# A two-layer token kernel whose last token rounds and first expert are put into one block of programs, with a new SBUF layout and other orders at the end

**Trace summary.** The page is one execution under the profiler, slowest core; times in us unless marked ns, Lnnn a source line. Parts: engine busy times, 40 slices in busy tenths (PEclk is TensorE's granted clock), DMA queues, the critical chain, the costliest instruction groups (busy, mean ns, idle before and its releaser), DMA issues.

```text
span 2094.5 us, 35357 instructions
## 1 busy us (share of the span) xinstructions
PE 1948.3 (93%) x11276; PEld 1682.3 (80%) x11277; DVE 984.8 (47%) x2254; ACT 739.7 (35%) x1709; POOL 784.4 (37%) x803
## 2 busy tenths in 40 slices
PE   3579999999999828999999999999999999999997
PEld 2468887787888617989889998999898898899986
DVE  3678999899998353342411242214224114221331
ACT  2235656655656343241411132113314114211231
POOL 0565676675674133250611143114305115201250
PEclk9589999999999858999999999999999999999999
DMA  6221343443443455150610033003305104301130
GB/s 197 97 87 54 139 163 117 139 158 118 155 142 117 146 173 156 50 178 19 189 50 30 30 120 115 30 30 120 107 20 171 59 30 150 97 13 47 53 107 11
DMA packets 152260, 208.68 MB, mean 100 GB/s; under 512 B 12830, under 2 KB 78622, under 8 KB 152197
## 3 DMA queue, kind: packets, MB, share of 16 engines
q1 hardware_dynamic: 111125, 114.14, 17.2%
q10 hardware_dynamic: 25344, 50.33, 6.7%
q0 software_dynamic: 15728, 43.38, 6.6%
HBM read 140.98 MB, written 68.37 MB: 100 GB/s over the span
## 4 chain that ended last, share of the span: by engine, by line
PE 61%; ACT 0%; issue 0%; DMA 0%; POOL 0%; POOLq 0%; DVEq 0%; ACTq 0%; DVE 0%
PE bank L1742 24%; PE bank L1750 23%; PE bank L1715 6%; PE bank L1695 6%; PE bank L1673 1%; PE bank L1704 1%; DMA tg<-t_d,idx_t 0%; PE bank L1679 0%; ACT w_hi L1606 0%; ACT w_hi L1607 0%; DMA slots<-slot_d 0%; POOLq L1447 0%; POOL out_dram L1485 0%; DVEq L1388 0%; ACT inT_hi L1592 0%
## 5 line engine op out<-in xcount | busy, mean ns | idle before, releaser
L1833 DVE SCALAR_TENSOR_TENSOR hT_lo<-bank,hT_hi 128x256 fp32r<-128x256 f32 x352 | 149.1, 424 | 656.8 <-ACT hT_hi L1637 656.8
L1637 ACT ACTIVATE hT_hi<-bank 128x256 fp32r<-128x256 f32 x352 | 135.1, 384 | 747.9 <-PE bank L1742 747.9
L1742 PE MATMUL bank<-inT_hi,w_lo 128*128 128x256 f32 x1408 | 398.5, 283 | 0.0
L1742 PE MATMUL bank<-inT_lo,w_hi 128*128 128x256 f32 x1408 | 398.3, 283 | 0.0
L1742 PE MATMUL bank<-inT_hi,w_hi 128*128 128x256 f32 x1408 | 396.8, 282 | 0.0
L1485 POOL DMA_INDIRECT out_dram<-ob,idx_x x46 | 46.5, 1010 | 637.1 <-DVE ob L1843 619.7
L1750 PE MATMUL bank<-w_hi,hT_hi 128*128 128x512 f32 x704 | 279.9, 398 | 0.0
L1742 PEld LDWEIGHTS bank<-inT_hi,w_hi 128*128 128x128 f32 x1408 | 269.0, 191 | 13.3
L1742 PEld LDWEIGHTS bank<-inT_lo,w_hi 128*128 128x128 f32 x1408 | 269.0, 191 | 12.0
L1750 PE MATMUL bank<-w_lo,hT_hi 128*128 128x512 f32 x704 | 277.7, 394 | 0.0
L1750 PE MATMUL bank<-w_hi,hT_lo 128*128 128x512 f32 x704 | 274.1, 389 | 0.0
(11 more groups left out here) (303 smaller groups left out, 3988.2 us busy)
## 6 DMA issues: line engine op xcount, KB each, us to landing
stage<-in_L_ffn_W_dram SPq DMA_DIRECT2D x256, 256.0 KB, 3.5
X<-in_x_dram SPq DMA_DIRECT2D x16, 1024.0 KB, 5.2
t_d<-tt ACTq DMA_DIRECT2D x16, 1024.0 KB
x_d<-x ACTq DMA_DIRECT2D x16, 1024.0 KB, 6.7
out_dram<-y ACTq DMA_DIRECT2D x16, 1024.0 KB, 8.4
xs<-in_x_dram SPq DMA_DIRECT2D x16, 768.0 KB
cw_a<-in_L_xattn_conv_w_dram SPq DMA_DIRECT2D x2, 1024.0 KB, 17.5
cw_b<-in_L_xattn_conv_w_dram SPq DMA_DIRECT2D x2, 1024.0 KB, 19.7
```

The source lines that it names most:

```text
L1637: act.activation(hT_hi[:, f % 4, :], hb[f % 4][:, 0:CN], ACT.Relu).then_inc(e_hh, 1)
L1742: last = pe.matmul(hb[f % 4][:, 0:CN], l[:, k, fs], r[:, k, :], start=(n == 0), stop=(n == 3 * KB - 1))
L1833: dve.scalar_tensor_tensor(out=hT_lo[:, f % 4, :], in0=hb[f % 4][:, 0:CN], scalar=0.0, in1=hT_hi[:, f % 4, :].bitcast(F32), op0=ALU.max, o ...
```

**Old kernel.**

| | us |
|---|---|
| time, median of 3 runs (range) | 2095.22 (2095.07 to 2097.52) |
| the profiled execution's own time | 2096.39 |
| its span | 2094.5 |
| TensorE matmuls busy | 1948.3 (93%) |
| VectorE busy | 984.8 (47%) |
| ScalarE busy | 739.7 (35%) |
| GpSimd busy | 784.4 (37%) |

**Task.**

```python
x = x + tanh(g_xattn[0]) * memory_shift(ctx, layernorm(x), conv_w, conv_b)      # shifted rows, conv rows, ctx rows
x = x + tanh(g_ffn[0])   * (dequant(quant(layernorm(x))) @ dequant(quant(weight)).T + bias)
x = x + tanh(g_xattn[1]) * attention(relu(layernorm(x) @ U.T), relu(ctx @ U.T) * D_param, ctx)   # 77 keys
t = layernorm(x)
probs = softmax(t @ Wr); idx = argmax(probs); pmax = max(probs)
pos   = running count of tokens of expert idx
# pos < 1280:  out = pmax * (relu(t @ W1[idx]) @ W2[idx]);  otherwise out = t
x = x + tanh(g_ffn[1]) * out
```

**Patch.**

- The experts' programs are functions now (`experts_on_sync` and so on), called at the end of each engine's program in the token block. There is one block. What the end of the block guaranteed is waited for by semaphores (the plan by `c_v`, the stores by `s_t`, `s_x3`, `s_y`, the scatters by `s_slot`).
- SBUF is laid out so that the small tiles of the token stage come first, the ring of weights next, and `w1_hi`, `w2_hi`, `w1_lo`, `w2_lo` of the experts over big tiles of the token stage that come free early. The plan has a room of its own, `plan_room`.
- High and low parts of the first expert's weight blocks are made at set places in the last rounds, the rest after the plan. `e_hi` is split into `e_h1` and `e_h2`.
- In the round where group 15 is in stage c, TensorE does `project(0)` and `project(1)` before the attention products. The variance of the last two groups is made by `bn_stats` on VectorE rather than by squares on ScalarE.
- In the last round the slots are scattered before `y` is made, and `x3_d` is stored before `t_d`.
- The units of the first expert no longer wait for the first chunk's inputs, which are turned after the units.

```diff
+            def experts_on_sync(sp):
+                ...
+                load_weights(0, RING, RING + 2)
+                sp.wait_ge(s_slot, 16 * T * NG)
+                sp.dma_start(slots[:, :, :].rearrange("p c w -> p (c w)"),
+                             slot_d.rearrange("(p c) w -> p (c w)", p=P)).then_inc(e_slots, 16)
+                load_weights(0, RING + 2)
...
+                pool.wait_ge(c_v, PLANNED)
+                pool.wait_ge(e_slots, 16)
+                pool.wait_ge(s_t, 16 * NG)
+                unit_inputs(0)
+                chunk_inputs(0)
+                pool.wait_ge(s_x3, 16 * NG)
+                pool.wait_ge(s_y, 16 * NG)
+                pool.memset(ob[:, :, :], 0.0).then_inc(e_ini, 1)
...
+                def first_high(which, f):
+                    s = f % RING
+                    act.wait_ge(e_w[s], 32 * (f // RING + 1))
+                    if which == 1:
+                        act.wait_ge(p_cu, KB * NG)
+                        act.activation(w1_hi[:, :, f * P:f * P + P], w1_block(f), ACT.Copy).then_inc(e_h1, 1)
+                    else:
+                        act.wait_ge(v_x3, T * (NG - T + f // T + 1))
+                        act.activation(w2_hi[:, f, :], w2_block(f), ACT.Copy).then_inc(e_h2, 1)
...
+                def experts():                      # ScalarE
+                    act.sem_inc(u_h, NF)
+                    for f in range(RING + 2, RING + 4):
+                        first_high(1, f)
+                        first_high(2, f)
+                    unit_inputs(0)
+                    for f in range(RING + 4, FB):
+                        first_high(1, f)
+                        first_high(2, f)
+                    act.wait_ge(c_v, PLANNED)
+                    act.wait_ge(s_y, 16 * NG)
+                    act.wait_ge(s_t, 16 * NG)
+                    ...
...
+                turn_unit(0)                        # TensorE
+                pe.wait_ge(c_v, PLANNED)
+                ...
+                with pe.Fori(begin, end) as u:
+                    unit(0, u, None)
+                pe.wait_ge(u_out, end + 1)
+                pe.wait_ge(u_il, end + 1)
+                turn_chunk(0)
...
+                def experts():                      # VectorE
+                    dve.sem_inc(u_hl, NF)
+                    for f in range(FIRST_LOW, RING):
+                        first_low(1, f)
+                        if f >= RING // 2:
+                            first_low(2, f)
+                    unit_inputs(0)
+                    for f in range(RING, FB):
+                        first_low(1, f)
+                        first_low(2, f)
+                    ...
...
+                if final(c):                        # ScalarE, stage body
+                    for f in range(RING // 2):
+                        high(2, f)
                 up(1)
+                if final(c):
+                    for f in range(RING // 2, RING):
+                        high(2, f)
...
+                if final(c):
+                    high(1, 0)
+                if final(d):
+                    for f in range(1, RING):
+                        high(1, f)
+                if late(d):
+                    rstd_late(d)
+                elif d is not None:
                     squares(...)
...
+                draining = c is not None and b is None
                 linear(0)
                 ...
+                if draining:
+                    project(0)
                 if d is not None:
                     for j in range(T):
                         wait(pe, a_al, T * d + j + 1)
                         last = pe.transpose(b_s[0:L, j * P:j * P + P], al[:, j, :], ident[:, :])
                     last.then_inc(p_ca, 1)
                 linear(2)
+                if draining:
+                    project(1, logits)
                 attend(0)
...
+                def late_moments(j):                # VectorE
+                    if not late(d):
+                        return
+                    wait(dve, v_x3, T * d + j + 1)
+                    st_, mv, _, _ = ln["b"]
+                    settled(dve)
+                    dve.bn_stats(st_[:, j, :], x3[:, (d % 2) * T + j, :]).then_inc(v_sd, 1)
+                    ...
+                if final(d):
+                    low(1, 0)
+                    for f in range(2, RING // 2):
+                        low(2, f)
```

More of the change, by code:

```diff
@@ L13 @@
+import math
 from contextlib import ExitStack
@@ L108, in flamingo_two_layers, with tb @@
         counts = sb("counts", [P, E], F32)
-        with nc.sbuf_tensor("stage", [P, RING, 2, D], F32) as stage:
-            pass
         tok = ExitStack()
         tok.__enter__()
[L115 to L121, removed]
+        smalls_size = [0]
+        def tb(name, shape, dt):
+            size = math.prod(shape[1:]) * {F32: 4, F32R: 4, I32: 4, BF16: 2, FP8: 1}[dt]
+            smalls_size[0] += -(-size // 32) * 32
+            return tok.enter_context(nc.sbuf_tensor(name, shape, dt))
         tri = tb("tri", [P, P], BF16)
@@ L133, in flamingo_two_layers @@
         maskb = tb("maskb", [L, NG], F32)
[L134 to L137, removed]
         wr_sb = tb("wr_sb", [P, KB, E], F32)
         eps = tb("eps", [P, 1], F32)
-        X = tb("X", [P, T * T, D], F32)
         q8 = tb("q8", [P, T, D], FP8)
@@ L151, in flamingo_two_layers @@
         wr_hl, cwr = tb("wr_hl", [P, KB, 2 * E], F32R), tb("cwr", [L, B, 2 * E], F32R)
-        la, lb, lg, rsc = (small(n, T, E) for n in ("la", "lb", "lg", "rsc"))
+        la = small("la", T, E)
         sum_c, nm_c, sq_c, rs_c = small("sum_c", T), small("nm_c", T), small("sq_c", T), small("rs_c", T * T)
@@ L163, in flamingo_two_layers @@
         pay = small("pay", T, 2)
+        inputs_end, smalls_end = 2 * KB * CN * 4, smalls_size[0]
+        assert smalls_end >= inputs_end
+        with nc.sbuf_tensor("stage", [P, RING, 2, D], F32) as stage:
+            pass
+        xs = tb("xs", [P, T, D], F32)
+        n1 = tb("n1", [P, T, D], F32)
+        with nc.sbuf_tensor("cw_a", [P, RATE // 2, KB, D], F32) as cw_a:
+            pass
+        xdT_hi = tb("xdT_hi", [P, KB, G], F32R)
+        xdT_lo = tb("xdT_lo", [P, KB, G], F32R)
+        wd_hi = tb("wd_hi", [P, KB, D], F32R)
+        wd_lo = tb("wd_lo", [P, KB, D], F32R)
+        uw_hi = tb("uw_hi", [P, KB, D], F32R)
+        uw_lo = tb("uw_lo", [P, KB, D], F32R)
+        X = tb("X", [P, T * T, D], F32)
+        LATE = NG - 2
+        v_sd = sem("v_sd")
         s_xs, s_x, s_uq, s_cx, s_t, s_x3, s_y, s_slot = (sem("s_" + n) for n in ("xs", "x", "uq", "cx", "t", "x3", "y", "slot"))
@@ L200, in flamingo_two_layers, with final @@
         STEPS = NG + STAGES - 1
+        def final(g):
+            return isinstance(g, int) and g == NG - 1
         def groups(t):
@@ L293, in flamingo_two_layers @@
             cwr_bank = bank[bank_of["cwr"]][0:L, 384:384 + B * 2 * E].rearrange("l (b w) -> l b w", b=B)
-        junk = tb("junk", [P, T, D], F32)
         x2T_hi = tb("x2T_hi", [P, KB, G], F32R)
@@ L299, in flamingo_two_layers @@
         up_lo = tb("up_lo", [P, KB, G], F32R)
+        junk = tb("junk", [P, T, D], F32)
+        junk_d = tb("junk_d", [P, T, D], F32)
+        x3 = tb("x3", [P, 2 * T, D], F32)
+        tt = tb("tt", [P, T, D], F32)
+        y = tb("y", [P, T, D], F32)
+        with nc.sbuf_tensor("plan_room", [P, 1536], F32) as plan_room:
+            pass
         uq = tb("uq", [P, 2, KB, L], F32R)
@@ L305, in flamingo_two_layers @@
         alT_lo = tb("alT_lo", [L, G], F32R)
[L306 to L309, removed]
+        lb, lg, rsc = (small(n, T, E) for n in ("lb", "lg", "rsc"))
         def convolved(eng):
@@ L336, in load_weight_block @@
             sp.dma_start(stage[:, s, 1, :], w2v[ds(e * F + f * P, P), :]).then_inc(e_w[s], 16)
-        plan = X[0:1, 0:T, :].rearrange("o i d -> o (i d)")
-        onesc = X[:, T - 1, 0:P]
+        plan = plan_room[0:1, 0:1536 - P]
+        onesc = plan_room[:, 1536 - P:1536]
         taken = [0]
@@ L344, in scratch @@
             taken[0] = at + n
-            assert taken[0] <= (T - 1) * D
+            assert taken[0] <= 1536 - P
             return plan[:, at:at + n]
@@ L466, in _ @@
                 load_weight_block(sp, 0, f)
[L468 to L471, removed]
+            experts_on_sync(sp)
         @block.gpsimd
@@ L494, in body @@
                 if e is not None:
+                    if final(e):
+                        scatter_slots(e)
                     wait(pool, v_ys, 3 * (e + 1))
@@ L501, in body @@
                                            ALU.mult, ALU.add).then_inc(g_y, 1)
-                    scatter_slots(e)
+                    if e < NG - 1:
+                        scatter_slots(e)
                 if a is not None:
@@ L567, in _ @@
                 body(*groups(t))
-            pool.wait_ge(v_x3, T * (NG - T + 1))
+            pool.wait_ge(p_co, T * NG)
             pool.iota(cidx, [[1, CI]], base=0, channel_multiplier=0,
@@ L576, in _ @@
```

(81 more changed lines are left out.)

837 lines of the change are left out of this document (441 added, 396 removed).

**Forecast.** TensorE bounds nearly everywhere except the last token rounds and experts' start. There 17 us to the low part, about 3 us stall and some 3 us clock, less about 3.5 us turn, net some 20 us: 2075 us, range 2066 to 2083.

**Effect.** About level: a run takes 0.28% less time than it did.

The kernel with the change takes 2088.56 us (median of 6 runs, 2087.54 to 2090.80) against 2095.14 us (6 runs, 2092.36 to 2097.52): ratio 0.9972, 95% interval 0.9962 to 0.9982. That is 6.6 us less, about a third of the 20 us forecast, and outside the range of 2066 to 2083 us. The profiled execution took 2089.99 us, its span is 2088.3 us.

The account below looks back on a forecast made before the run.

Parts of the forecast that it names:

- the experts start in the same block: Between plan and first unit: token fetch follows the plan at once, slot load hides behind it, 12.2 us becoming about 10.
- a stall of 3 us in the first unit: In the first expert's first unit: weights split in idle time of the last rounds spare TensorE about 3 us.
- The turn of the first chunk: At the experts' start: no longer before the first unit, it stands alone after the units and costs about 3.5 us.
- the filled gap: Third round from the end: two projections ahead of the attention products fill most of VectorE's 5.23 us wait; 5 us gained.
- 3 us of clock: Last token rounds: a fuller drain spares TensorE some 3 us of half clock.
- the moments on VectorE: Last token rounds: the moments moved to VectorE count as nothing, since the last comes after the routing.
- The rival of the prediction: Inserted splits delay attention, plan and unit input, time staying near 2097 us; chances within 0.2% 0.03, slower 0.02.

**Why the prediction had the right direction and missed the size.**

The forecast was 2075 us, 20 us less; the change gave 6.6 us less (2088.56 us against 2095.14 us). In the traces the stretch from the third round from the end to the steady pace of the first chunk fell from 127.5 to 119.5 us, and the rest of the kernel stayed at 1264 us. The steps of the forecast add up to 19.5 us on that stretch, 11.5 us more than came. Of these, 5.6 us were missed in the last token rounds, 2.6 us in the first unit, 2.4 us at the first chunk's turn and 0.9 us between the plan and the first unit.

**The main cause of the gain is that the experts start in the same block.** This was forecast, and nearly in its size: some 12 us less between the plan and the first unit. From the last step of the plan to the moment when the first unit's input is split it took 23.4 us before and 12.4 us after. Of these 11 us, some 5.7 us are the block: with two blocks put back and all else of the change kept, that stretch took 18.1 us, and the kernel 2091.47 us. In the time of the whole kernel that is 2 to 3 us, less than in the stretch, and still the largest part that a run shows. GpSimd's first expert instruction then came 4.5 us behind the plan's last row, and the load of the slots behind that. The other part, 5.5 us, is only the first chunk's turn, moved behind the units. With the turn put back in front, the stretch before the unit grew by 5.5 us, the one behind it shrank by 5.9 us, and the kernel took 2089.65 us. The two parts add up to the whole 11 us; that the slots are scattered before `y` in the last round was not undone alone.

**A step that failed: no wait inside the first unit was looked for.** The prediction took a stall of 3 us in the first unit, put down to unfinished weight splits, to be a gain once the splits were made early. That stall, 2.39 us for ScalarE's `hu`, did go. But the unit took 30.8 us before and 30.4 us after: TensorE waits 2.90 us for the gather of the next unit instead. That gather stands on GpSimd behind a store, and the change had put VectorE's release of the store behind its last weight splits, where the kernel before had it ahead of them. With that release moved ahead of the unit's input, and nothing else, the wait vanished, the unit took 28.3 us, and the kernel took 2084.94 us, a ratio to the kernel before of 0.9952 where the change has 0.9972. So some 4 us were lost to the place of three lines.

**The turn of the first chunk was priced at 3.5 us and took 5.9 us.** The stretch from the unit's result to the chunk's steady pace went from 7.0 to 12.8 us. The transposes, high and low parts account for 4.4 us (11.4 less 7.0 us in the trace with the early release); the other 1.5 us are the clock, which fell in the chunk's first products in the trace of the change. It did not with the early release (1.00 from 806 us on), nor in the traces with two blocks and with late splits, which kept the wait for the second gather, so what makes it fall there is open. The lines of the change:

```profile
816.00:818.00 2.00, 2.00 (x14) 2.00 (x13) 0.25 (x1) 0.38 (x1) 1.25 (x2) 0.61 0.46 119
818.00:820.00 2.00, 2.00 (x12) 2.00 (x12) 0.17 (x1) 0.10 (x1) 0.00 (x0) 0.53 0.51 143
```

(the seventh figure after the stretch is the granted clock: mostly its lower level, 1.2 GHz, behind waits of TensorE of 2.90 us at 802 us, 1.04 us at 811 us and 2.01 us at 813 us).

**The step that missed most: the last token rounds were priced at 5 us for the filled gap and 3 us of clock, and gave 2.4 us up to the end of the plan.** The 5 us were read from an idle time of VectorE, 5.23 us, with nothing put against it. On TensorE the gap was two waits, 3.63 us for ScalarE's `al` and 1.41 us for VectorE's `alT_lo`, and both are gone in that round. TensorE's waits there in the kernel before, then in the one after:

```profile
706.45 1.69 PE L883 MATMUL bank<-ident,al 128*77 128x128 f32 x4 [3.63 <-ACT al L648]
...
709.54 1.22 PE L758 MATMUL bank<-cxb,alT_hi 77*128 77x512 f32 x2 [1.41 <-DVE alT_lo L1101]
```

```profile
705.81 0.47 PE L1442 MATMUL bank<-x2T_hi,uw_hi 128*128 128x512 f32 x1 [1.00 <-DVE rpe L1697]
...
721.13 1.22 PE L1371 MATMUL bank<-cxb,alT_hi 77*128 77x512 f32 x2 [2.07 <-DVE x L1689]
```

The order of the projections works: the round took 34.8 us before, 31.9 us after, and 34.7 us with the order alone undone. But part of the gap moved rather than closed. TensorE waits 1.00 us for VectorE's `rpe` ahead of the projections. VectorE's sums wait 5.08 us for the attention products that now come later, and TensorE then waits 2.07 us for VectorE, after which the clock is down to its lower level for some 6 us from 721 us. In the kernel before it was down from about 704 to 717 us. Half a microsecond more went in the following stretch, where the plan itself ran 1.2 us longer, from its first instruction at 758.07 us to its last at 768.62 us against 759.68 to 769.06 us.

**That the moments on VectorE come to nothing was right for the time.** With the squares back on ScalarE the kernel took 2088.15 us; the third round from the end took 31.6 us against 31.9 us, and the plan came 2.3 us later in its stretch, which the medians do not show.

**The early splits were expected to spare TensorE a stall, and are worth next to nothing.** The stall for `hu` is gone without them too. With all splits after the plan the kernel took 2089.72 us, which can't be told from the change, and the whole stretch grew by 0.9 us: VectorE's 16 low parts of the first eight blocks end at 775.5 us, and the unit's input comes only at 780.2 us; the 16 of the other blocks stand behind that input in either kernel.

The rival of the prediction, that the inserted splits would eat the gain, did not come true. The sum of what was measured: 2.9 us (the round) less 0.5 us (to the plan's end), 11.1 us (to the unit), 0.4 us (the unit), less 5.9 us (the chunk's start), in all 8.0 us. The medians show 6.6 us. Where the round begins varied from 700.58 to 704.73 us over eight traces, also between kernels with the same instructions up to there (704.46 us and 700.58 us), so 2 us between the two can't be laid to the change.

**What to carry to other kernels.**

When a start is pulled forward, follow the chain of the next input as well: here the first unit began 11.5 us sooner in the trace, and the second gather, tied to a store that was released late, took part of it back. Release what another engine waits for before a long row of work of your own, not after it, and when code is moved, look whether a release has changed its place in it. Work put into idle time ahead of a wait earns little if the engine is idle again just before the same wait; and a serial piece that is moved from before a phase to behind it is no gain until something runs beside it.

**What the runs showed of the hardware.**

GpSimd was all but stopped during one row of low parts that VectorE subtracted back to back, and not during another. In the kernel before, a copy of one column took 8.59 us and ended at 804.56 us, with VectorE's last low part at 804.51 us; the same kind of copy took 0.18 us in the quiet.

```profile
795.97 8.59 POOL L1520 COPY idx_xu<-slots 128x1 int32 x1 [1.99 <-DMA out_dram<-obu,idx_xu]
804.51 0.18 POOL L1521 COPY gpu<-slots 128x1 f32 x1
```

In the kernel after it was the building of an indirect store, 4.54 us against 1.0 us, which ended 0.90 us behind the row (790.61 us), and with the early release a copy of 5.43 us. But in the row before the unit's input, 12 low parts from 773.93 to 781.24 us in the kernel before, such a copy took 0.39 us and two indirect gathers 1.13 and 1.17 us:

```profile
776.09 0.39 POOL L1508 COPY idx_tu<-slots 128x1 int32 x1 [1.42 <-DMA slots<-slot_d]
777.46 1.13 POOL L1480 DMA_INDIRECT tgu<-t_d,idx_tu  x1 [0.98 <-POOL idx_tu L1508]
```

By the Trainium skill, "GPSIMD Engine Reference", section Key points, GpSimd shares its SBUF interfaces with VectorE and contends with VectorE instructions that have two SBUF inputs. The trace agrees for the later row: the low parts read `stage` and `w_hi`, both in SBUF, and the delay lasts as long as the row. The same low parts in the earlier row cost GpSimd 0.1 to 0.4 us an instruction, so a row of them is not enough for the stop, and what else it takes is open.

It may go the other way too. Two of the plan's steps over 280 elements took 0.98 and 0.90 us while GpSimd made `y` (763.66 to 767.22 us), and the same two steps 0.44 us each in the kernel before, where GpSimd made no `y` at that time. No run here took `y` away, so that is a reading and not a test.
